# Side neighbours of the convolution tiles copied by ACT on their own partitions, corners taken straight from the stored projection

## The chip, the cores and the metric

One Trainium2 chip, one NeuronCore of it. The time is the device time of one execution of the whole program, in microseconds (us). Its engines are named as in the profile: PE (matrix multiply; PEld is its loading of weights), DVE (vector), ACT (scalar), POOL (GpSimd) and SP (which here only issues transfers); 16 DMA engines move data.

## The reference

The input x is 8 samples of 256 channels of 128 x 128 pixels. Layer 0, per sample: a 1 x 1 projection to 256 channels; a small network on its channel means chooses which channels to keep and three scales and shifts; relu; the first 128 channels go through depthwise convolutions of 3 x 3, 5 x 5 and 7 x 7 whose weights are shifted per sample; the 3 x 128 results are projected by 1 x 1 to 256 channels and x is added. Layer 1: a 1 x 1 projection to 16 maps, a two-dimensional Fourier transform, a gain per frequency that follows from the two strongest directions of the spectrum, the inverse transform, a 1 x 1 projection back to 256 channels, and the layer's own input added.

```
h    = relu(pw1 @ x + b);  w_i = dw_i * (1 + scale_i) + shift_i          # i: 3x3, 5x5, 7x7
y    = pw @ concat(dwconv(h[:128], w_3), dwconv(.., w_5), dwconv(.., w_7)) + x
out  = y + w_out @ ifft2(gain * fft2(w_in @ y))
```

## The kernel before, in words

Samples run one after the other; each has these stages. *A*: x comes in 32 chunks, is split into two f16 halves, and the projection is stored in `arena`. *B*: the small network, on tiny tiles, with the weights of the convolution. *C*: the depthwise convolutions as matrix products on tiles of 8 rows x 16 columns. *D*: the 1 x 1 projection and the sum. *E*: the transform. While sample n is in C, the last step of layer 1 for sample n - 1 is done in the same loop ("mix"): its block results are loaded from DRAM, two matmuls and two additions per chunk are made, and the output is stored. Sample 0 has a C without mix.

In `arena` the 128 partitions are the 8 x 16 pixels of a tile: partition = 16 * row + column. The free dimension is (block of 16 channels, tile column 0..7, tile row 0..15, high or low half, channel): a block is 8 runs of 512 elements. C goes through 8 blocks of 16 channels, so 128 channels per sample. A channel is 9 matmuls (`channel`, L1227): three passes, and in each one on the tile itself (`arena`), one on its upper and lower neighbours (`side`) and one on its left and right neighbours and corners (`ends`). `side` and `ends` hold, for one block, the neighbouring tiles' edge pixels on the partitions of those pixels: `side[i]` is the block moved by one tile row, `ends[i]` by one tile column, the corners by both; the corners lie on partitions that are half a tile width away from their own, so that one matmul takes edges and corners. There are two of each (i = 0, 1), for even and odd blocks. They are filled on POOL's queue (`load_side`, `load_corners`, L469 to L481) for block b + 2 as soon as block b's last channel is through PE, and PE waits for them at the second matmul of a block (L1230 to L1233).

Around it, in C: results lie in four PSUM tiles (`ps[0]` to `ps[3]`, channel mod 4). ACT copies each into one of four staging tiles `gst` (L583) once the transfer that last read that tile has landed (`g_out`); SP then issues the store to DRAM (`conv_out`, L364), and after every 4 channels the mix's transfers (`out<-yst` L328, `xr<-block_out` L321, `work<-enhanced` L315 and L316), in one queue in the order of the program. PE may be four channels ahead of ACT's copies. For every 4 channels PE gathers weights into PSUM (L1243), ACT copies them (`high_taps`, L576), DVE subtracts (L849) and spreads them into Toeplitz matrices (L853, L858), two buffers deep.

In B, ACT makes three tanh (L565 to L568), then two copies of the weights (L571), and from sample 1 on the last copies of the transform of the sample before (L627), for which PE waits (L1359).

Of the kernel before, what the change touches and what calls it, by code (L numbers as in the profile page):

```python
# [66 lines left out]
def build(nc, t):  # L67
    with ExitStack() as ctx:
# [149 lines left out]
        side_in = [sem(f"side_in{i}") for i in range(2)]  # L218
# [22 lines left out]
        XI1 = 16 * NCH // XSLOTS  # L241
        YI = 16 * NCH
        J4 = NCH // 4
        SIDE, ENDS = 32 * NCB // 2, 64 * PAD * NCB // 2

# [209 lines left out]
        @block.gpsimd  # L455
        def _(pool):
            PL = nc.gpsimd
            pool.sem_inc(glo_done, C2)
            for i in range(2):
                PL.memset(side[i][:, :], 0.0).then_inc(setup, 1)  # L460
                PL.memset(ends[i][:, :], 0.0).then_inc(setup, 1)
            pool.wait_ge(setup, SETUP)
            pool.sem_inc(passed["pool"], 1)

            def copy_columns(to, rows, i):
                for x in range(PAD):
                    pool.dma_start(to[x:x + P - TX + 1:TX, :], rows[x:x + P - TX + 1:TX, :]).then_inc(ends_in[i], 16)

            def load_side(b, i):  # L469

                rows = side[i][:, :].rearrange("p (x f) -> p x f", x=NTX)
                block = arena[:, bass.ds(b * BLK, BLK)].rearrange("p (x f) -> p x f", x=NTX)
                pool.dma_start(rows[P - PAD * TX:P, :, 2 * CB:STEP], block[P - PAD * TX:P, :, 0:RUN]).then_inc(side_in[i], 16)  # L473
                pool.dma_start(rows[0:PAD * TX, :, 0:RUN], block[0:PAD * TX, :, 2 * CB:STEP]).then_inc(side_in[i], 16)
                copy_columns(ends[i][TX - PAD:P, STEP:BLK], arena[TX - PAD:P, bass.ds(b * BLK, BLK - STEP)], i)
                copy_columns(ends[i][0:P, 0:BLK - STEP], arena[0:P, bass.ds(b * BLK + STEP, BLK - STEP)], i)

            def load_corners(i):

                copy_columns(ends[i][TX // 2 - PAD:P, STEP:BLK], side[i][TX - PAD:P, 0:BLK - STEP], i)  # L480
                copy_columns(ends[i][TX // 2:P, 0:BLK - STEP], side[i][0:P, STEP:BLK], i)  # L481

            def phase_c(n):
                pool.wait_ge(hi_done, n * NCH + NCH)
                pool.wait_ge(lo_done, n * NCH + (NCH + C2))
                pool.sem_inc(passed["pool"], 1)
                for i in range(2):
                    load_side(i, i)
                for i in range(2):
                    pool.wait_ge(side_in[i], n * SIDE + 32)  # L490
                    pool.sem_inc(passed["pool"], 1)
                    load_corners(i)
                with pool.Fori(0, NCB // 2 - 1) as jj:
                    for i in range(2):
                        pool.wait_ge(conv_ready, n * P + jj * (2 * CB) + ((i + 1) * CB + CY))
                        pool.sem_inc(passed["pool"], 1)
                        load_side(jj * 2 + (i + 2), i)
                        pool.wait_ge(side_in[i], n * SIDE + jj * 32 + 64)
                        pool.sem_inc(passed["pool"], 1)
                        load_corners(i)  # L500
# [13 lines left out]
        def _(act):  # L514
# [36 lines left out]
            def phase_a(n):  # L551
# [5 lines left out]
                for s in range(4):  # L557
                    relu_chunk(n, J4 - 1, s)
                    if s < 2:
                        high_input(n, J4 - 1, s + 2)  # L560

            def phase_b(n):

                act.wait_ge(fc_dve, n * FD + OFFSETS)
                S.activation(offt[:, :], off[:, :], ACT.Tanh).then_inc(fc_act, 1)  # L565
                act.wait_ge(fc_act, n * FA + 1)
                S.activation(th[:, 0:3], offt[:, 0:3], ACT.Tanh, scale=0.5).then_inc(fc_act, 1)
                S.activation(th[:, 3:6], offt[:, 3:6], ACT.Tanh).then_inc(fc_act, 1)  # L568
                for i in range(2):
                    act.wait_ge(fc_dve, n * FD + (ADDED + 1 + i))  # L570
                    S.copy(wtap[:, i * TAPS0:TAPS0 + i * (TAPS - TAPS0)], tap_sum[i]).then_inc(taps_high, 1)  # L571
# [3 lines left out]
                act.wait_ge(t_ready, n * NV + k + 1)  # L575
                S.copy(vhi[i], v_at).then_inc(v_high, 1)  # L576

            def conv_group(n, j, more):
                for g in range(4):
                    for s in range(4):  # L580
                        act.wait_ge(conv_ready, n * P + j * 16 + (4 * g + s + 1 + CY))
                        act.wait_ge(g_out[s], n * (16 * P // 4) + j * 64 + 16 * (g + 1))
                        S.copy(gst[s].rearrange("p (g e s) -> p g e s", e=2, g=GROUPS), conv_groups(ps[s][:, 0:OUT3]))\  # L583
                            .then_inc(conv_out, 1)
                        if s == 1 and (more or g < 2):
                            high_taps(n, j * 4 + (g + 2), g % 2)

            def phase_c(n):
                high_taps(n, 0, 0)
                high_taps(n, 1, 1)  # L590
                with act.Fori(0, J4 - 1) as j:
                    conv_group(n, j, True)
                conv_group(n, J4 - 1, False)

            def phase_d(n):

# [497 lines left out]
        def _(pe):  # L1094
# [119 lines left out]
            def channel(n, jj, i, c):  # L1214
# [310 lines left out]
```

## Time and profile before

| | us |
|---|---|
| median of 3 runs (lowest, highest) | 5118.72 (5115.02, 5121.70) |
| the profiled execution | 5123.4 |
| its span in the profile | 5121.6 |
| PE busy | 4395.5 (86%) |
| DVE busy | 2914.6 (57%) |
| ACT busy | 2155.8 (42%) |
| POOL busy | 1299.1 (25%) |

Busy shares are means over all stages. Matmuls are pipelined and their ends are modelled, so PE's share is not a share of its peak. 1.8 us of the profiled execution lie outside the span. The mean granted TensorE clock is 0.929.

### The profile page before, as it was taken

What the parts mean: (1) busy time and instruction counts of PE and PEld (TensorE: products, weight loads), DVE (VectorE), ACT (ScalarE), POOL (GpSimd) and SP (SyncE); (2) the same over time, 40 slices, a digit from 0 to 9 for tenths busy, and PEclk for the clock granted to TensorE, in tenths of its full rate; (3) what the DMA queues carried; (4) which work ended last, traced back from release to release, by engine and by line L of the source; (5) the groups of instructions that cost most, each with busy time, mean ns of one, the idle gap of its engine ahead of it and who ended that gap; (6) DMA issues with size and microseconds to landing.
All of it is one profiled execution on the core that took longest, in us unless ns stands there. A gap on an engine that the chain in (4) does not pass through costs nothing.

```text
span 5121.6 us, 106020 instructions
## 1 busy us (share of the span) xinstructions
PE 4395.5 (86%) x31816; PEld 3056.4 (60%) x31816; DVE 2914.6 (57%) x5667; ACT 2155.8 (42%) x4073; POOL 1299.1 (25%) x1160
## 2 busy tenths in 40 slices
PE   8789988899888998789977999889997799987963
PEld 4666566565665656656566555665566665665641
DVE  5762478525775257742677336782367723786233
ACT  5344443444434454343633445334453354533410
POOL 1235012350123402234022430225202151122510
PEclk9899999999989999899999999999998999998975
DMA  5579559994699847998479974899658996499938
GB/s 162 152 235 328 183 152 299 319 311 167 171 298 320 295 164 197 293 324 283 151 206 300 325 254 147 245 303 330 225 160 256 299 337 213 134 291 305 332 123 275
DMA packets 860391, 1263.11 MB, mean 247 GB/s; under 512 B 101742, under 2 KB 496287, under 8 KB 860096
## 3 DMA queue, kind: packets, MB, share of 16 engines
q1 hardware_dynamic: 823232, 1167.98, 68.9%
q0 software_dynamic: 36864, 91.31, 8.9%
q8 instruction: 172, 2.82, 0.2%
q14 instruction: 123, 1.01, 0.1%
HBM read 689.64 MB, written 478.15 MB: 228 GB/s over the span
## 4 chain that ended last, share of the span: by engine, by line
PE 51%; DVE 16%; SPq 9%; issue 8%; DMA 7%; ACT 2%; DVEq 1%; ACTq 0%
PE ps L1280 20%; PE ps L1290 8%; DMA conv_out<-work 6%; PE ps L1139 5%; DVE work L853 4%; PE ps L1123 3%; SPq L315 3%; DVE yst L878 3%; DVE work L858 2%; SPq L321 2%; PE ps L1108 2%; PE ps L1227 2%; PE ps L1146 2%; PE ps L1128 1%; PE ps L1312 1%
## 5 line engine op out<-in xcount | busy, mean ns | idle before, releaser
L1227 PE MATMUL ps<-work,arena 128*128 128x384 f16 x3072 | 1094.3, 356 | 343.3 <-ACT work L583 252.1
L583 ACT COPY work<-ps 128x384 f32<-128x384 f32 x1024 | 486.9, 488 | 1160.2 <-DMA conv_out<-work 976.1
L910 DVE SCALAR_TENSOR_TENSOR yst<-ps,xr 128x512 f32<-128x512 f32 x512 | 329.7, 686 | 1055.2 <-PE ps L1280 1006.1
L1227 PE MATMUL ps<-work,side 128*128 128x224 f16 x3072 | 838.0, 273 | 0.1
L1280 PE MATMUL ps<-work,pwh 128*128 128x512 f16 x3072 | 755.2, 383 | 67.7 <-issue 67.7
L1227 PE MATMUL ps<-work,ends 128*128 128x192 f16 x3072 | 792.3, 258 | 0.0
L1227 PEld LDWEIGHTS ps<-work,arena 128*128 (+1 forms) x3072 | 448.2, 146 | 486.6 <-issue 400.3
L853 DVE TENSOR_TENSOR work<-work,k_mask 128x2304 f16<-128x2304 f16 x512 | 691.4, 1350 | 3.9
L473 POOL DMA_DIRECT2D side<-arena x64 | 43.8, 684 | 2310.9 <-DVE arena L710 1357.2
L506 POOL TENSOR_TENSOR work<-work 128x1536 f16<-128x1536 f32 x128 | 396.9, 3101 | 658.6 <-ACT work L604 658.6
L1280 PEld LDWEIGHTS ps<-work,pwh 128*128 128x128 f16 x3072 | 303.5, 104 | 379.9 <-issue 79.7
L1290 PEld LDWEIGHTS ps<-k_winT,yst 128*128 128x128 f32 x4096 | 496.8, 192 | 35.6
L1227 PEld LDWEIGHTS ps<-work,ends 128*128 128x128 f16 x3072 | 447.8, 146 | 99.4 <-issue 38.6
L1290 PE MATMUL ps<-k_winT,yst 128*128 128x16 f32 x4096 | 474.5, 258 | 0.0
L506 POOL TENSOR_TENSOR work<-arena,work 128x1536 f16<-128x1536 f32 x128 | 397.0, 3102 | 289.8 <-ACT work L604 289.8
L1227 PEld LDWEIGHTS ps<-work,side 128*128 128x128 f16 x3072 | 460.1, 150 | 6.5 <-issue 6.0
L849 DVE TENSOR_TENSOR work<-psv,work 128x768 f16<-128x768 f32 x256 | 245.1, 958 | 304.3 <-ACT work L576 297.2
L701 DVE TENSOR_TENSOR work<-xr,work 128x512 f16<-128x512 f32 x512 | 329.6, 686 | 130.9 <-ACT work L535 129.5
L1139 PE MATMUL ps<-w1h,work 128*128 128x128 f16 x4096 | 395.3, 222 | 0.0
L1280 PE MATMUL ps<-work,pwl 128*128 128x512 f16 x1536 | 379.3, 384 | 0.0
L878 DVE TENSOR_TENSOR yst<-ps,xr 128x512 f32<-128x512 f32 x512 | 327.7, 681 | 90.6 <-PE ps L1210 71.5
L1139 PE MATMUL ps<-w1l,work 128*128 128x128 f16 x2048 | 363.4, 222 | 0.0
(185 smaller groups left out, 6591.1 us busy)
## 6 DMA issues: line engine op xcount, KB each, us to landing
xr<-in_x SPq DMA_DIRECT2D x512, 512.0 KB, 7.3
conv_out<-work SPq DMA_DIRECT2D x1024, 192.0 KB, 4.4
block_out<-yst SPq DMA_DIRECT2D x256, 512.0 KB, 5.6
xr<-block_out SPq DMA_DIRECT2D x256, 512.0 KB, 5.7
out<-yst SPq DMA_DIRECT2D x256, 512.0 KB, 4.5
arena<-conv_out SPq DMA_DIRECT2D x128, 768.0 KB, 7.9
work<-conv_out SPq DMA_DIRECT2D x120, 768.0 KB, 7.9
side<-arena POOLq DMA_DIRECT2D x128, 360.0 KB, 8.5
```

Of the source, the lines that this page charges most:

```text
L315: sp.dma_start(enh_in[i][0:2 * M, :], e_flat[:, px]).then_inc(e_in[i], 16)
L506: PL.tensor_tensor(glo[s % 2], gl[s], gh[s % 2], ALU.subtract).then_inc(glo_done, 1)
L583: S.copy(gst[s].rearrange("p (g e s) -> p g e s", e=2, g=GROUPS), conv_groups(ps[s][:, 0:OUT3]))\
L701: ins = V.tensor_tensor(low, xr_tiles(s)[:, h], high, ALU.subtract)
L849: V.tensor_tensor(vlo, v_at, vhi[i], ALU.subtract).then_inc(v_low, 1)
L853: V.tensor_tensor(toep[i][:, h, :, 0:T1].rearrange("p c (e f) -> p c e f", e=3), v.unsqueeze(2).to_broadcast([P, VCH, 3, VEL]), k["mask1"] ...
L878: ins = V.tensor_tensor(yst[g % 2][:, h, :], ps[4 + h][:, :], xr[g][:, h, :], ALU.add)
L910: ins = V.scalar_tensor_tensor(out=yst[g][:, h, :], in0=ps[2 * g + h][:, :], scalar=1.0 / (PW1_SCALE * PW_SCALE), in1=xr[s][:, h, :], op0= ...
L1139: mm = T.matmul(ps[2 + g][:, r * P:(r + 1) * P], part[g][:, h, r * P:(r + 1) * P], w[:, h, 0:P], start=False, stop=(r == ROWS - 1 and h == ...
L1227: return T.matmul(out, lhs, rhs, start=start, stop=stop, skip_group_check=True)
L1280: mm = T.matmul(ps[2 * g + h][:, :], w[:, q, h * P:(h + 1) * P], parts[d][:, 2 - q if g else q], start=(i == 0 and q == 0), stop=(i == 2 a ...
L1290: mm = T.matmul(ps[4 + g][:, r * M:(r + 1) * M], yst[g][:, h, r * P:(r + 1) * P], k["winT"][:, h, :], start=(h == 0), stop=(h == KH - 1))
```

## The change

`side` is filled by ACT: source and destination of an upper or lower neighbour lie on the same partitions, so four copies (`side_piece`, 64 partitions x 4 tile columns x 480 elements of f16 each) do per block what two DMAs did. They are made for the next block, one behind every fourth channel's copy; those of block 0 stand in B, behind the tanh. The corners are read from `arena` instead of `side`, by 12 DMAs of 3 partitions x 7 x 480 elements in place of 6 DMAs of 8 partitions x 3584 elements, and wait for nothing. PE waits for ACT's four copies instead of the two DMAs.

```diff
-        SIDE, ENDS = 32 * NCB // 2, 64 * PAD * NCB // 2
+        SIDE, ENDS = 4 * NCB // 2, 96 * PAD * NCB // 2
...
-            def load_side(b, i):
...
-                pool.dma_start(rows[P - PAD * TX:P, :, 2 * CB:STEP], block[P - PAD * TX:P, :, 0:RUN]).then_inc(side_in[i], 16)
-                pool.dma_start(rows[0:PAD * TX, :, 0:RUN], block[0:PAD * TX, :, 2 * CB:STEP]).then_inc(side_in[i], 16)
+            def load_ends(b, i):
+
                 copy_columns(ends[i][TX - PAD:P, STEP:BLK], arena[TX - PAD:P, bass.ds(b * BLK, BLK - STEP)], i)
                 copy_columns(ends[i][0:P, 0:BLK - STEP], arena[0:P, bass.ds(b * BLK + STEP, BLK - STEP)], i)
-
-            def load_corners(i):
-
-                copy_columns(ends[i][TX // 2 - PAD:P, STEP:BLK], side[i][TX - PAD:P, 0:BLK - STEP], i)
-                copy_columns(ends[i][TX // 2:P, 0:BLK - STEP], side[i][0:P, STEP:BLK], i)
+                corners = ends[i][:, :].rearrange("p (x f) -> p x f", x=NTX)
+                block = arena[:, bass.ds(b * BLK, BLK)].rearrange("p (x f) -> p x f", x=NTX)
+                for x in range(PAD):
+                    for up in range(2):
+                        r0, to, at = (TY - PAD, 2 * CB, 0) if up else (0, 0, 2 * CB)
+                        for left in range(2):
...
+                            n_p = (PAD - 1) * TX + 1
+                            pool.dma_start(corners[q0:q0 + n_p:TX, tx, to:to + RUN], block[p0:p0 + n_p:TX, sx, at:at + RUN])\
+                                .then_inc(ends_in[i], 16)
...
+            def side_piece(b, i, w):
+
+                rows = side[i][:, :].rearrange("p (x f) -> p x f", x=NTX)
+                block = arena[:, bass.ds(b * BLK, BLK)].rearrange("p (x f) -> p x f", x=NTX)
+                x = slice(w % 2 * (NTX // 2), (w % 2 + 1) * (NTX // 2))
+                p, to, at = (slice(P // 2, P), 2 * CB, 0) if w < 2 else (slice(0, P // 2), 0, 2 * CB)
+                S.copy(rows[p, x, to:to + RUN], block[p, x, at:at + RUN]).then_inc(side_done[i], 1)
+
             def phase_b(n):
...
                 S.activation(th[:, 3:6], offt[:, 3:6], ACT.Tanh).then_inc(fc_act, 1)
+                act.wait_ge(lo_done, n * NCH + (NCH + C2))
+                act.sem_inc(passed["act"], 1)
+                for w in range(4):
+                    side_piece(0, 0, w)
...
-            def conv_group(n, j, more):
+            def conv_block(n, jj, i, more):
                 for g in range(4):
                     for s in range(4):
...
+                    if more or i == 0:
+                        side_piece(jj * 2 + (i + 1), 1 - i, g)
...
-                        pe.wait_ge(side_in[i], n * SIDE + jj * 32 + 32)
-                        pe.wait_ge(ends_in[i], n * ENDS + jj * (64 * PAD) + 64 * PAD)
+                        pe.wait_ge(side_done[i], n * SIDE + jj * 4 + 4)
+                        pe.wait_ge(ends_in[i], n * ENDS + jj * (96 * PAD) + 96 * PAD)
```

On ACT in stage B, before (`work5` holds the weights, `xr1` and `yst` the sums of taps, `offt` and `th` the six offsets):

```order
L565 ACTIVATE offt<-off 128x6 [waits fc_dve]
L567 ACTIVATE th<-offt 128x3 [waits fc_act]
L568 ACTIVATE th<-offt 128x3
L571 CAST work5<-xr1 128x1152 [waits fc_dve]
L571 CAST work5<-yst 128x1920 [waits fc_dve]
```

and the same place in the changed kernel:

```order
L569 ACTIVATE offt<-off 128x6 [waits fc_dve]
L571 ACTIVATE th<-offt 128x3 [waits fc_act]
L572 ACTIVATE th<-offt 128x3
L564 COPY side0<-arena 64x4x480 [waits lo_done]
L564 COPY side0<-arena 64x4x480 x3
L579 CAST work5<-xr1 128x1152 [waits fc_dve]
L579 CAST work5<-yst 128x1920 [waits fc_dve]
```

The four copies now stand ahead of the two copies of the weights, and of all that ACT does behind those.

On ACT in C, a group of four channels of the changed kernel and the first copy of the next (`work2` holds the staging tiles, `psv` the gathered weights; before, the same rows stand there without L564):

```order
L591 COPY work2<-ps1 128x384 [waits g_out1,conv_ready]
L589 REGISTER_ALU
L591 COPY work2<-ps2 128x384 [waits g_out2,conv_ready]
L589 REGISTER_ALU
L591 COPY work2<-ps3 128x384 [waits g_out3,conv_ready]
L564 ISA
L564 COPY side1<-arena 64x4x480
L589 REGISTER_ALU
L590 REGISTER_ALU [waits conv_ready]
L591 COPY work2<-ps0 128x384 [waits g_out0]
```

A copy for the next block's `side` follows each fourth channel's copy; the fourth of them stands behind the block's last channel.

On POOL's queue in the loop of C, before:

```order
L473 ISA [waits conv_ready]
L473 DMA side0<-arena 48x8x480
L474 ISA
L474 DMA side0<-arena 48x8x480
...
L467 DMA ends0<-arena 8x3584
L498 REGISTER_ALU
L467 DMA ends0<-side0 8x3584 [waits side_in0]
L467 DMA ends0<-side0 8x3584 x5
```

and after (the two repeated rows stand there 6 and 12 times):

```order
L467 ISA [waits conv_ready]
L467 DMA ends0<-arena 8x3584
...
L483 ISA
L483 DMA ends0<-arena 3x7x480
...
L494 REGISTER_ALU
```

14 issues with a wait between them have become 18 without one.

## Rows read from the trace of the kernel before

**Rows 1.** Waits: engine, line, tile, then who; us in total, times, longest

```profile
ACT work L583 <- DMA conv_out<-work: 976.1, 319, 11.5
```

**Rows 2.** Stage C of samples 1 to 7, seven windows: sum and mean of them

```profile
sum 1592.00, PE 1297.36 PEld 1034.64 DVE 1285.75 ACT 548.03 POOL 320.66; mean PE 185.34 PEld 147.81 DVE 183.68 ACT 78.29 POOL 45.81
```

**Rows 3.** Sample 1, windows of blocks 0, 1, 6, 7 (columns in the first line)

```profile
core 0: us, PE busy (x) PEld busy (x) DVE busy (x) ACT busy (x) POOL busy (x), PEclk, DMA share, GB/s
742.60:766.60 24.00, 22.31 (x184) 18.13 (x184) 22.75 (x36) 9.57 (x19) 0.00 (x0) 0.93 0.88 282
766.60:798.10 31.50, 23.70 (x184) 18.93 (x184) 23.77 (x37) 10.28 (x22) 7.58 (x14) 0.84 0.97 283
...
914.30:945.30 31.00, 23.70 (x184) 18.85 (x184) 23.54 (x37) 10.24 (x21) 7.58 (x14) 0.89 0.98 291
945.30:968.20 22.90, 20.68 (x168) 16.90 (x168) 19.82 (x31) 8.29 (x18) 0.00 (x0) 1.00 0.89 301
```

**Rows 4.** Sample 0, windows of blocks 1 and 7, the same columns

```profile
192.30:214.70 22.40, 18.85 (x176) 17.00 (x176) 19.15 (x29) 10.39 (x21) 7.62 (x14) 1.00 0.75 206
...
329.00:348.40 19.40, 17.96 (x160) 16.25 (x160) 14.42 (x22) 9.05 (x19) 0.00 (x0) 1.00 0.57 189
```

**Rows 5.** POOL in time, start of sample 1's block 2: start, us, what, idle before

```profile
798.68 0.68 POOL L473 DMA_DIRECT2D side<-arena  x1 [18.47 <-PE ps L1227]
```

**Rows 6.** SP's queue in time: block 1 (first row), start of block 2

```profile
791.17 0.35 SPq L316 DMA_DIRECT2D work<-enhanced  x1
...
805.43 1.83 SPq L316 DMA_DIRECT2D work<-enhanced  x1
807.99 2.62 SPq L364 DMA_DIRECT2D conv_out<-work  x4
```

**Rows 7.** ACT in time there: copies of channel 15, then channels 0 and 4

```profile
797.91 0.48 ACT L583 COPY work<-ps 128x384 f32<-128x384 f32 x1 [0.37 <-PE ps L1227]
801.26 1.01 ACT L583 COPY work<-ps 128x384 f32<-128x384 f32 x2 [2.87 <-DMA conv_out<-work]
...
812.79 1.04 ACT L583 COPY work<-ps 128x384 f32<-128x384 f32 x2 [7.79 <-DMA conv_out<-work]
```

**Rows 8.** PE in time there: first matmul of channel 0 and of channel 8

```profile
798.11 0.38 PE L1227 MATMUL ps<-work,arena 128*128 128x384 f16 x1 [0.24 <-issue]
...
813.41 0.38 PE L1227 MATMUL ps<-work,arena 128*128 128x384 f16 x1 [4.09 <-ACT work L583]
```

**Rows 9.** Groups by line and shape: busy us, mean ns, idle before

```profile
L571 ACT CAST work<-yst 128x1920 f16<-128x1920 f32 x8 | 14.3, 1791 | 7.3 <-DVE yst L826 7.3
L571 ACT CAST work<-xr 128x1152 f16<-128x1152 f32 x8 | 9.2, 1152 | 22.1 <-DVE xr L826 22.1
L467 POOL DMA_DIRECT2D ends<-side x384 | 201.6, 530 | 333.2 <-DMA side<-arena 309.9 <-issue 23.3
```

**Rows 10.** POOL's DMA queue (packets, MB, share of 16 engines); its issues (KB each, us to landing)

```profile
q0 software_dynamic: 36864, 91.31, 8.9%
...
side<-arena POOLq DMA_DIRECT2D x128, 360.0 KB, 8.5
...
ends<-arena POOLq DMA_DIRECT2D x384, 56.0 KB, 7.6
ends<-side POOLq DMA_DIRECT2D x384, 56.0 KB, 3.8
```

**Rows 11.** ACT and PE in time, end of stage B of sample 1

```profile
717.94 0.19 ACT L568 ACTIVATE th<-offt 128x3 f32<-128x3 f32 x1
724.63 1.55 ACT L627 COPY work<-ps 128x512 f32<-128x512 f32 x3
726.24 0.80 PE L1359 MATMUL ps<-k_dft_fwd,work 128*128 128x128 f32 x2 [5.39 <-ACT work L627]
```

**Rows 12.** PE's idle time and its clock in sample 0: blocks 1, 2; a window

```profile
203.30 0.38 PE L1227 MATMUL ps<-work,arena 128*128 128x384 f16 x1 [1.47 <-ACT work L583]
226.78 0.51 PE L1227 MATMUL ps<-work,arena 128*128 128x384 f16 x1 [2.50 <-ACT work L583]
226.90:230.40 3.50, 3.50 (x17) 2.55 (x18) 2.29 (x3) 2.24 (x5) 1.44 (x3) 0.51 0.91 212
```

More of the change, by code:

```diff
@@ L217, in build @@
         v_ready, v_high, v_low = sem("v_ready"), sem("v_high"), sem("v_low")
-        side_in = [sem(f"side_in{i}") for i in range(2)]
+        side_done = [sem(f"side_done{i}") for i in range(2)]
         ends_in = [sem(f"ends_in{i}") for i in range(2)]
@@ L467, in copy_columns @@
                     pool.dma_start(to[x:x + P - TX + 1:TX, :], rows[x:x + P - TX + 1:TX, :]).then_inc(ends_in[i], 16)
-            def load_side(b, i):
-                rows = side[i][:, :].rearrange("p (x f) -> p x f", x=NTX)
-                block = arena[:, bass.ds(b * BLK, BLK)].rearrange("p (x f) -> p x f", x=NTX)
-                pool.dma_start(rows[P - PAD * TX:P, :, 2 * CB:STEP], block[P - PAD * TX:P, :, 0:RUN]).then_inc(side_in[i], 16)
-                pool.dma_start(rows[0:PAD * TX, :, 0:RUN], block[0:PAD * TX, :, 2 * CB:STEP]).then_inc(side_in[i], 16)
+            def load_ends(b, i):
                 copy_columns(ends[i][TX - PAD:P, STEP:BLK], arena[TX - PAD:P, bass.ds(b * BLK, BLK - STEP)], i)
                 copy_columns(ends[i][0:P, 0:BLK - STEP], arena[0:P, bass.ds(b * BLK + STEP, BLK - STEP)], i)
-            def load_corners(i):
-                copy_columns(ends[i][TX // 2 - PAD:P, STEP:BLK], side[i][TX - PAD:P, 0:BLK - STEP], i)
-                copy_columns(ends[i][TX // 2:P, 0:BLK - STEP], side[i][0:P, STEP:BLK], i)
+                corners = ends[i][:, :].rearrange("p (x f) -> p x f", x=NTX)
[4 more added lines that the diff above has]
+                        for left in range(2):
+                            p0 = r0 * TX + (TX - PAD + x if left else x)
+                            q0 = p0 + (-(TX // 2) if left else TX // 2)
+                            tx, sx = (slice(1, NTX), slice(0, NTX - 1)) if left else (slice(0, NTX - 1), slice(1, NTX))
+                            n_p = (PAD - 1) * TX + 1
+                            pool.dma_start(corners[q0:q0 + n_p:TX, tx, to:to + RUN], block[p0:p0 + n_p:TX, sx, at:at + RUN])\
+                                .then_inc(ends_in[i], 16)
             def phase_c(n):
@@ L487, in phase_c @@
                 for i in range(2):
[L488 to L492, printed above, removed]
+                    load_ends(i, i)
                 with pool.Fori(0, NCB // 2 - 1) as jj:
@@ L496, in phase_c @@
                         pool.sem_inc(passed["pool"], 1)
[L497 to L500, printed above, removed]
+                        load_ends(jj * 2 + (i + 2), i)
             def phase_d(n):
@@ L576, in high_taps @@
                 S.copy(vhi[i], v_at).then_inc(v_high, 1)
-            def conv_group(n, j, more):
+            def conv_block(n, jj, i, more):
                 for g in range(4):
                     for s in range(4):
-                        act.wait_ge(conv_ready, n * P + j * 16 + (4 * g + s + 1 + CY))
-                        act.wait_ge(g_out[s], n * (16 * P // 4) + j * 64 + 16 * (g + 1))
+                        act.wait_ge(conv_ready, n * P + jj * (2 * CB) + (i * CB + 4 * g + s + 1 + CY))
+                        act.wait_ge(g_out[s], n * (16 * P // 4) + jj * 128 + (i * 64 + 16 * (g + 1)))
                         S.copy(gst[s].rearrange("p (g e s) -> p g e s", e=2, g=GROUPS), conv_groups(ps[s][:, 0:OUT3]))\
                             .then_inc(conv_out, 1)
-                        if s == 1 and (more or g < 2):
-                            high_taps(n, j * 4 + (g + 2), g % 2)
+                        if s == 1 and (more or i == 0 or g < 2):
+                            high_taps(n, jj * 8 + (i * 4 + g + 2), g % 2)
+                    if more or i == 0:
+                        side_piece(jj * 2 + (i + 1), 1 - i, g)
             def phase_c(n):
@@ L590, in phase_c @@
                 high_taps(n, 1, 1)
-                with act.Fori(0, J4 - 1) as j:
-                    conv_group(n, j, True)
-                conv_group(n, J4 - 1, False)
+                with act.Fori(0, J4 // 2 - 1) as jj:
+                    for i in range(2):
+                        conv_block(n, jj, i, True)
+                for i in range(2):
+                    conv_block(n, J4 // 2 - 1, i, False)
             def phase_d(n):
```

## The prediction

> **What bounds the kernel now.** I first read the list of waits for the tiles that the change touches. ACT's copy of a channel's result waits 976 us in all for the store that last read its staging tile [rows 1]. These waits lie in stage C, so I cut C into windows. With mix it takes 1592.0 / 7 = 227.4 us per sample [rows 2].
>
> Cut by block, it falls into two kinds. Blocks 1 to 6 of sample 1 take (945.30 - 766.60) / 6 = 29.8 us each; blocks 0 and 7 take 24.0 and 22.9 [rows 3]. The reader should look at POOL's column there: the slow blocks hold its 14 issues, the fast ones none, since the neighbours of blocks 0 and 1 are fetched ahead of C and nothing is left to fetch during block 7. I call them loaded and free blocks. In loaded blocks the DMA engines are full (share 0.97 to 0.98 in the rows shown), in free ones not (0.88, 0.89), while PE and DVE do the same work in both: DVE is busy 22.75 us of 24.0 in block 0 and 23.77 of 31.5 in block 1. Over all seven samples a loaded block takes (227.4 - 24.0 - 22.9) / 6 = 30.1 us. Sample 0, without mix, shows the same in small: (329.00 - 192.30) / 6 = 22.8 us per loaded block, 19.4 for block 7, at a DMA share of 0.75 and 0.57 [rows 4].
>
> The chain inside one loaded block says how a full DMA stops PE. POOL issues the loads when the last channel of the block before is done, at 798.68 [rows 5]. SP's queue works in order. An issue that took it 0.35 us before the loads takes 1.83 now, so that the stores of channels 0 to 3 go out from 807.99 on [rows 6]. ACT's copy of channel 0 was made at 801.26, but that of channel 4, into the same staging tile, waits 7.79 us until 812.79 [rows 7], and PE, four channels ahead, stands still 4.09 us before channel 8 [rows 8]. So stage C with mix is bound by DMA traffic in 6 x 7 = 42 loaded blocks, and only by PE and DVE, nearly equal, in free ones.
>
> **What the change does, part by part.**
>
> *Less traffic.* POOL's queue holds 8.9% of the 16 engines over the span: 456 us, or 7.1 us for each of 64 blocks [rows 10]. Of its 91.3 MB, 128 side transfers of 360 KB make 47.2 and two times 384 `ends` transfers of 56 KB make 44.0. By bytes a block's side costs 3.7 us of all 16 engines, its old corners (half the `ends`) 1.7. The new corners are 12 x 3 x 7 x 960 B = 0.24 MB per block, 1.2 us by bytes. If each cost instead as much as a 56 KB transfer (1.7 / 6 = 0.29 us), they would cost 3.4. I take 1.2, since their runs are those of the side transfers and 20 KB each is far below 56 KB, and keep 3.4 as a bound. A loaded block then loses 3.7 + 1.7 - 1.2 = 4.2 us of DMA work, at least 2.0. In the row a 56 KB transfer's share is 0.29 us though it lands after 3.8 to 7.6, because many overlap. The Trainium skill (DMA: Bandwidth & Descriptors, Rules for kernel authors) warns that transfers under 64 KB pay mostly overhead, and its table (Bandwidth) has 0.68 us for 4 KB and 0.95 for 64 KB. An estimate from those, 0.73 us x 12 = 8.8 us per block, would turn the saving into a loss of about 3 us; the trace's 0.29 for 56 KB does not agree with it.
>
> *POOL.* 18 issues of 0.53 us [rows 9] take 9.5 us and no wait. With the longest of the median landings, 8.5 us [rows 10], the last is there after 18 us, within any block. They go out at POOL's pace, so the burst at the start of a block, which delayed SP, is thinner too. POOL has nothing else in C.
>
> *ACT's copies.* A copy of 1920 f32 to f16 takes 1.79 us [rows 9]; I take that for 1920 f16 elements. 256 of them are 458 us of ACT time. Per block that is 7.2 us on top of some 10, of 24 or more: ACT does not become the bound, and a copy delayed inside a block has PE's lead of four channels as cover.
>
> *The wait at a block's start.* Here there is no cover. The fourth copy stands behind channel 15's. That copy starts at 797.91 and takes 0.48 [rows 7]; the piece would end at 800.18. PE's second matmul of the block would run at 798.11 + 0.38 = 798.5 [rows 8], so it waits 1.7 us, 7 times per sample. In a loaded block I let it cost nothing: ACT's copy of channel 0 sits 2.87 us until 801.26 for its staging tile anyway [rows 7], and channel 0 would be ready about then. Without that cover it costs 1.7.
>
> *A loaded block with mix after.* DMA: 30.1 - 4.2 = 25.9 us if the engines stay full. PE and DVE: a free block 7 takes 22.9, plus 0.9 for the two gatherings of weights that it lacks (PE is busy 18.85 against 17.96 in sample 0 [rows 4]), plus 1.7, together 25.5. The two are close, so the DMA will not be quite full; I add 0.5 and take 26.4. That is 3.7 us less, x 42 = -155 us.
>
> *Free blocks.* Block 7 pays the 1.7 in seven samples: +12 us. Block 0 has no such wait.
>
> *Sample 0.* PE and DVE need 18.85 and 19.15 us in a loaded block [rows 4]. With 0.2 for gaps and the wait, 21.0 instead of 22.8: six times, -11, and +1.7 for block 7. The clock should hold: the wait leaves PE idle some 1.7 us. An idle time of 1.47 us in block 1 left the granted clock at 1.00 (2.4 GHz) [rows 4, 12]; one of 2.50 was followed by 3.5 us at 0.51, the lower level of 1.2 GHz, hence a loss of about 1.7 us of work [rows 12]. If the waits also cost that, sample 0 and the seven blocks 7 lose 24 us more.
>
> *Stage B.* Four copies, 7.2 us, are put behind the tanh that ends at 718.13, so until 725.3. Behind them come both copies of the weights, 1.15 + 1.79 [rows 9], until 728.2, and only then the copies of L627, which ran at 724.63 and for whose end PE was already waiting (5.39 us idle) [rows 11]. So C starts 3.6 us later; ACT's idle time before L571 covered the other half. What is late next is PE's last transform step and with it the weights of block 0. Sample 0 has no L627, but DVE's use of the weights moves alike; I count eight times, +29 us.
>
> **Sum.** -155 + 12 - 9 + 29 = -123 us. The profiled execution took 5123.4 us, so 5000; it lay 4.7 us above the median of the three runs, so I predict **4996 us**.
>
> **Rivals.**
>
> *The wait is not hidden in loaded blocks.* For it speaks that PE, DVE and DMA are then within 2 us of one another, with two weight buffers and four staging tiles between them. A block takes 25.9 + 1.7 = 27.6, and the gain is 2.5 x 42 = 105: 5046 us. The dear corners (28.1 per block) end nearby, at 5067.
>
> *The DMA leaves the path.* If the thinner burst no longer delays SP at all and free blocks hide half of the wait in waits of their own, a loaded block takes 23.8 + 0.8 = 24.6: -231 + 6 - 9 + 25 = -209, so 4910 us. For it speaks that in sample 0, with the DMA idle a quarter of the time, the stall comes all the same: there the burst does it.
>
> *Slower: SP's order, not the traffic, is the limit.* If the stores stay late because SP's queue runs in order behind the mix, the relief is nothing, and 56 waits of 1.7 plus 29 us in B are added: 5243 us. It decides below a relief of (95 + 29) / 48 = 2.6 us per loaded block. Against it: the free blocks have the same order and the same mix, and no such stall.
>
> *Slower by POOL.* If each of POOL's issues had to wait for a DVE instruction, four more would make the loads late and PE would wait for `ends` instead. The issues average 0.53 us beside a DVE that is busy nearly all the time [rows 3, 9], so I give it almost nothing, in the chance below. The Trainium skill (SBUF — State Buffer, SBUF: two separate sides) describes such a lock of the port that both use; the trace does not show it here.
>
> **How the numbers follow.** Forecast 0.50, wait not hidden 0.25, DMA off the path 0.15, slower by either mechanism 0.06, gains and losses cancelling 0.04. Runs before differ by up to 0.13%, so 0.2% (10 us) is about what can be told from no change. Faster 0.90, same 0.04, slower 0.06. The range reaches most of the way to the case of the DMA off the path and past the dear corners: 4915 to 5080 us.
>
> **What would show it.** C with mix at about 24 + 6 x 26.4 + 24.6 = 207 us, its blocks 1 to 6 even with the others at a DMA share just below 1; the wait of ACT for stores far below 976 us and the idle time before channel 8 gone; a new wait of PE for L564 of about 1.7 us at block starts; ACT's busy time near 2156 + 458 = 2614 us; POOL's queue near 37 MB; 3.6 us more in B. I would be wrong if blocks 1 to 6 kept near 30 us, if PE waited for `ends`, or if a piece took much more or less than 1.79 us.

## The result: 4970.7 us, faster

The changed kernel takes 4970.74 us (median of 4 runs, 4970.07 to 4975.88) against 5120.21 before on the same chip: a ratio of 0.971, 95% interval 0.9696 to 0.9724. Predicted were 4996 us and a range of 4915 to 5080. The profiled spans are 4968.7 and 5121.6 us, 152.9 less where 123 were predicted.

The waits that the prediction spoke of, of ACT and of PE, in the same view as [rows 1] (us in total, times, longest):

```profile
ACT work L591 <- DMA conv_out<-work: 196.8, 156, 3.7
```

```profile
PE ps L1239 <- ACT side L564: 89.5, 56, 2.5
...
PE ps L1371 <- ACT work L639: 60.8, 8, 8.6
```

ACT's wait for stores has gone from 976 to 197 us. The new wait of PE at a block's start is there, 7 in each of 8 samples, 1.6 us on average. The third row is stage B: 38.6 us in the same view before.

Stage C with mix, seven windows as in [rows 2], and sample 1 block by block as in [rows 3] (all blocks but 4 and 5):

```profile
sum 1419.20, PE 1262.00 PEld 1018.05 DVE 1289.43 ACT 897.03 POOL 434.96; mean PE 180.29 PEld 145.44 DVE 184.20 ACT 128.15 POOL 62.14
```

```profile
core 0: us, PE busy (x) PEld busy (x) DVE busy (x) ACT busy (x) POOL busy (x), PEclk, DMA share, GB/s
738.40:762.90 24.50, 23.79 (x184) 18.89 (x184) 22.30 (x35) 15.61 (x24) 0.00 (x0) 0.88 0.86 271
762.90:789.30 26.40, 22.88 (x185) 18.39 (x185) 23.94 (x37) 16.93 (x26) 10.38 (x19) 0.94 0.99 314
789.30:814.70 25.40, 22.78 (x185) 18.43 (x185) 23.49 (x37) 16.90 (x25) 10.34 (x18) 0.93 1.00 313
814.70:840.40 25.70, 21.58 (x184) 17.45 (x184) 23.53 (x37) 17.28 (x26) 10.35 (x18) 1.00 0.99 322
...
891.00:919.10 28.10, 23.19 (x184) 18.49 (x184) 23.65 (x36) 17.75 (x27) 9.82 (x18) 0.94 0.95 294
919.10:943.10 24.00, 22.09 (x168) 17.76 (x168) 20.02 (x32) 10.54 (x19) 0.00 (x0) 0.93 0.84 288
```

C with mix fell by (1592.0 - 1419.2) = 172.8 us. Over all samples a loaded block takes 25.7 us (before 30.0 by the same cut), a free block 7 takes 23.7 (before 23.0). The DMA engines are still full in the loaded blocks: the share is 0.99 to 1.00 in the first three. They carry 313 to 322 GB/s there, more than before.

Sample 0, blocks 1, 2 and 7, as in [rows 4]:

```profile
194.50:215.20 20.70, 18.44 (x176) 16.93 (x176) 19.20 (x29) 17.00 (x25) 10.36 (x18) 1.00 0.59 183
215.20:237.60 22.40, 20.07 (x176) 17.89 (x176) 19.17 (x29) 17.05 (x25) 10.35 (x18) 0.92 0.53 167
...
320.50:340.10 19.60, 17.64 (x160) 16.14 (x160) 14.32 (x21) 10.37 (x19) 0.00 (x0) 1.00 0.54 181
```

A loaded block without mix takes 21.0 us on average, 22.4 where the clock fell. The whole of sample 0's C went from 176.6 to 166.1 us.

The start of block 2 of sample 1, on POOL, SP, ACT and PE, in place of [rows 5 to 8] (start, us, what, idle before):

```profile
789.29 3.27 POOL L467 DMA_DIRECT2D ends<-arena  x6 [14.78 <-PE ps L1239]
792.71 7.80 POOL L483 DMA_DIRECT2D ends<-arena  x12 [0.15 <-issue]
```

```profile
794.31 1.60 SPq L316 DMA_DIRECT2D work<-enhanced  x1
796.64 2.50 SPq L364 DMA_DIRECT2D conv_out<-work  x4
```

```profile
789.20 1.80 ACT L564 COPY side<-arena 64x1920 f16 x1
792.74 0.48 ACT L591 COPY work<-ps 128x384 f32<-128x384 f32 x1 [1.74 <-PE ps L1239]
```

```profile
789.25 0.38 PE L1239 MATMUL ps<-work,arena 128*128 128x384 f16 x1 [0.72 <-ACT work L591]
791.31 0.29 PE L1239 MATMUL ps<-work,side 128*128 128x224 f16 x1 [1.68 <-ACT side L564]
...
792.35 0.53 PE L1239 MATMUL ps<-work,arena 128*128 128x384 f16 x1
```

The piece behind channel 15 ends at 791.0 and PE's second matmul follows at 791.31. The stores of channels 0 to 3 go out 7.4 us after POOL's first issue (before 9.3), and ACT's copy of channel 0 now waits for PE, no longer for its staging tile. SP's slow issue, 1.60 us, is still there. In the last row a matmul that takes 0.33 us at 2.4 GHz takes 0.53: after the 1.68 us of idle the granted clock fell to 0.50, the lower level of 1.2 GHz, as the window behind it shows (columns as above, the clock is the third last number):

```profile
792.10:795.40 3.30, 3.30 (x22) 2.60 (x21) 2.69 (x6) 1.12 (x3) 2.90 (x6) 0.50 0.96 261
```

New work, by groups (busy us, mean ns, idle before) and by queue (packets, MB, share; KB each, us to landing), as in [rows 9, 10]:

```profile
L564 ACT COPY side<-arena 64x1920 f16 x192 | 344.7, 1795 | 3.5
L467 POOL DMA_DIRECT2D ends<-arena x384 | 209.1, 547 | 2290.1 <-DVE arena L722 1360.8 <-PE ps L1239 899.3 <-issue 27.5
L483 POOL DMA_DIRECT2D ends<-arena x768 | 453.4, 591 | 42.4 <-issue 7.7
```

```profile
q0 software_dynamic: 49152, 37.87, 3.6%
...
ends<-arena POOLq DMA_DIRECT2D x384, 56.0 KB, 3.8
ends<-arena POOLq DMA_DIRECT2D x768, 19.7 KB, 3.8
```

POOL's queue takes 3.6% of 4968.7 us, 2.8 us per block (7.1 before). The 64 copies for blocks 0 and 7, which are written outside the loop, stand in a group of their own with 1791 ns. In stage B of sample 1, in place of [rows 11]:

```profile
710.45 6.99 ACT L564 COPY side<-arena 64x1920 f16<-64x1920 f16 x4
...
720.09 1.53 ACT L639 COPY work<-ps 128x512 f32<-128x512 f32 x3
```

```profile
721.68 0.80 PE L1371 MATMUL ps<-k_dft_fwd,work 128*128 128x128 f32 x2 [8.62 <-ACT work L639]
```

### The profile page after: what moved, and what is told of

Same layout as the page of the kernel before. It is cut to its first block, busy times and chain, and to the rows that moved or that the text cites. A ratio compares the mean times of both kernels' runs of the same rounds, so it can differ in the third digit from the quotient of the medians.

```text
span 4968.7 us, 107018 instructions
## 1 busy us (share of the span) xinstructions
PE 4360.4 (88%) x31816; PEld 3041.2 (61%) x31816; DVE 2919.8 (59%) x5667; ACT 2603.8 (52%) x4329; POOL 1470.2 (30%) x1416
## 3 DMA queue, kind: packets, MB, share of 16 engines
q1 hardware_dynamic: 823232, 1167.98, 70.4%
q14 instruction: 131, 1.07, 0.1%
## 4 chain that ended last, share of the span: by engine, by line
PE 58%; DVE 13%; issue 12%; DMA 6%; ACT 4%; SPq 3%; POOL 2%; DVEq 1%; ACTq 0%; POOLq 0%
PE ps L1292 19%; PE ps L1302 9%; PE ps L1239 6%; PE ps L1151 6%; DMA conv_out<-work 4%; PE ps L1135 3%; DVE work L865 3%; PE ps L1120 2%; ACT side L564 2%; PE ps L1158 2%; PE ps L1140 2%; DVE work L870 2%; DVE yst L890 2%; PE ps L1324 1%; DVE work L713 1%
## 5 line engine op out<-in xcount | busy, mean ns | idle before, releaser
L1239 PE MATMUL ps<-work,arena 128*128 128x384 f16 x3072 | 1071.7, 349 | 111.2 <-DVE work L870 72.7
L1239 PE MATMUL ps<-work,side 128*128 128x224 f16 x3072 | 828.7, 270 | 89.5 <-ACT side L564 89.5
L467 POOL DMA_DIRECT2D ends<-arena x384 | 209.1, 547 | 2290.1 <-DVE arena L722 1360.8
L1292 PE MATMUL ps<-work,pwh 128*128 128x512 f16 x3072 | 755.3, 383 | 68.1 <-issue 65.6
L483 POOL DMA_DIRECT2D ends<-arena x768 | 453.4, 591 | 42.4 <-issue 7.7
L564 ACT COPY side<-arena 64x1920 f16 (+1 forms) x256 | 457.9, 1794 | 4.5
L616 ACT CAST work<-work 128x1536 f16<-128x1536 f32 x128 | 188.4, 1472 | 379.7 <-PE ps L1292 242.0
## 6 DMA issues: line engine op xcount, KB each, us to landing
conv_out<-work SPq DMA_DIRECT2D x1024, 192.0 KB, 4.1
```

The costliest lines, as they stand in the source:

```text
L483: pool.dma_start(corners[q0:q0 + n_p:TX, tx, to:to + RUN], block[p0:p0 + n_p:TX, sx, at:at + RUN])\
L564: S.copy(rows[p, x, to:to + RUN], block[p, x, at:at + RUN]).then_inc(side_done[i], 1)
L1292: mm = T.matmul(ps[2 * g + h][:, :], w[:, q, h * P:(h + 1) * P], parts[d][:, 2 - q if g else q], start=(i == 0 and q == 0), stop=(i == 2 a ...
```

## The experiments

Each ratio below is to runs of the kernel before on the same chip (medians 5120.94 to 5128.81 us), with its 95% interval. "Against the changed kernel" is the difference of two ratios times 5120 us, uncertain by some 10 us.

### Each half of the change alone

*e4_corners*: only the corners are taken from `arena`; `side` comes by its two DMAs, as before (edit against the changed kernel, cut).

```diff
-            def side_piece(b, i, w):
+            def load_side(b, i):
...
+                pool.dma_start(rows[P - PAD * TX:P, :, 2 * CB:STEP], block[P - PAD * TX:P, :, 0:RUN]).then_inc(side_in[i], 16)
+                pool.dma_start(rows[0:PAD * TX, :, 0:RUN], block[0:PAD * TX, :, 2 * CB:STEP]).then_inc(side_in[i], 16)
```

> The kernel before with the corners alone changed: 12 DMAs from the projection, no wait for side; side itself still by two DMAs per block. Theory T (bytes through the full DMA engines set a loaded block's time): 1.7 - 1.2 = 0.5 us less per loaded block, 42 of them, about 5099 us against 5120. Theory U (the stall comes from the burst at a block's start, of which the two side transfers are the larger part): no change or a little worse, since the corners now come in the same burst, 5120 to 5140 us.

*e5_side*: only the side copies by ACT; the corners by 6 DMAs from `side`, which wait for them.

```diff
+                copy_columns(ends[i][TX // 2 - PAD:P, STEP:BLK], side[i][TX - PAD:P, 0:BLK - STEP], i)
+                copy_columns(ends[i][TX // 2:P, 0:BLK - STEP], side[i][0:P, STEP:BLK], i)
...
+                        pool.wait_ge(side_done[1 - i], n * SIDE + jj * 4 + (4 + 4 * i))
+                        load_corners(1 - i)
```

> The side copies by ACT alone; the corners still come by 6 transfers from side, which now wait for ACT's fourth copy. Theory A (the change pays because both halves come together: corners read from the projection let the loads go out without waiting for side): the corners can only start when ACT's last piece is done, so at a block's start PE waits 1.7 us for the piece, then 6 issues of 0.53 and a landing of 3.8 us, 8.7 us in all, which is hidden by nothing. C with mix then takes about 250 us per sample, sample 0's C about 216, stage B the same +30: some 5346 us. Rival B (the saved 3.7 us of side traffic is what counts, and part of the wait lies in time in which the stores are behind anyway): about 5200 us, or below 5124 if the whole of it is hidden.

Both halves alone are slower than before: e4 1.0111 (1.0092 to 1.013, 5184.98 us), e5 1.072 (1.07 to 1.074, 5489.28 us). Together they are 2.9% faster.

In e4 POOL's queue moves fewer bytes than before, 85.06 MB, and takes more time of the engines, 9.1% or 7.4 us per block; a loaded block takes 1320.8 / 42 = 31.4 us (POOL's queue, then blocks 1 to 6 of seven samples):

```profile
q0 software_dynamic: 61440, 85.06, 9.1%
```

```profile
sum 1320.80, PE 987.36 PEld 784.77 DVE 989.28 ACT 422.11 POOL 485.98; mean PE 141.05 PEld 112.11 DVE 141.33 ACT 60.30 POOL 69.43
```

So the corners taken from `arena` bring nothing by their bytes; beside the side transfers they cost. Only part of the cost is engine time: the queue takes 0.3 us more per block, the loaded block 1.4. The DMA engines are less full, at 0.95 to 0.98 over blocks 1 to 6 of a sample where they had 0.99 to 1.00 before (sample 4, before and e4):

```profile
2638.60:2821.20 182.60, 140.53 (x1104) 111.11 (x1104) 141.33 (x217) 59.98 (x122) 46.28 (x84) 0.91 0.99 295
```

```profile
2658.60:2850.80 192.20, 141.71 (x1104) 112.47 (x1105) 141.29 (x217) 60.71 (x121) 69.45 (x120) 0.86 0.95 278
```

In e5 the traffic is small, but the wait stands where nothing covers it. Start of block 1 of sample 1, on POOL and on PE, and the block's window (its DMA share is 0.77):

```profile
813.66 3.19 POOL L467 DMA_DIRECT2D ends<-side  x6 [43.58 <-ACT side L566]
```

```profile
823.24 0.38 PE L1241 MATMUL ps<-work,side 128*128 128x224 f16 x1 [11.55 <-DMA ends<-side]
```

```profile
811.30:846.60 35.30, 22.82 (x185) 18.37 (x185) 23.84 (x37) 17.52 (x26) 6.38 (x12) 0.81 0.77 234
```

PE stands still 11.55 us at this block's start. A loaded block takes 35.4 us, close to the 23.7 that it needs without any loads or copies (e8 below) plus such a wait. My 5346 us had the price of the wait too low (8.7 us), and the rival's cover does not exist. What the corners from `arena` are worth beside ACT's copies is thus this wait, not their bytes.

### Is it engine time, or the burst?

*e6_paced*: e4 with the side transfers cut in 8 and released through the block; nearly the same bytes.

```diff
+                        for q in range(4):
+                            pool.wait_ge(conv_ready, n * P + jj * (2 * CB) + ((i + 1) * CB + CY + 2 + 3 * q))
+                            load_side(jj * 2 + (i + 2), i, slice(2 * q, 2 * q + 2))
```

> As e4 (the kernel before with the corners from the projection), but each block's side is fetched by eight transfers of 90 KB, two at a time, released when channel 2, 5, 8 and 11 of the block in progress is done, instead of two of 360 KB at its start. The bytes are those of e4. Theory T (bytes through full DMA engines set a loaded block's time): no better than e4, 5185 us or more. Theory U (the burst at a block's start holds up SP's issues and the stores of channels 0 to 3): the stall before channel 8 goes, loaded blocks 26 to 27.5 us, so about 4970 to 5030 us.

Measured 0.98 (0.9784 to 0.9817): 159 us below e4 at the same 85 MB. That is within theory U's range, though its loaded blocks are longer than it had, and theory T is out. The queue takes less engine time, a loaded block 1176.7 / 42 = 28.0 us, and PE's wait for ACT's copies is 126.5 us in all, against 333.9 in e4:

```profile
q0 software_dynamic: 73728, 85.09, 7.3%
```

```profile
sum 1176.70, PE 963.57 PEld 765.66 DVE 989.27 ACT 406.29 POOL 621.97; mean PE 137.65 PEld 109.38 DVE 141.32 ACT 58.04 POOL 88.85
```

*e7_noloads* leaves out, from the changed kernel, the loads of edges and corners for blocks 2 to 7; *e8_floor* leaves out ACT's side copies as well.

```diff
-                with pool.Fori(0, NCB // 2 - 1) as jj:
-                    for i in range(2):
...
-                        load_ends(jj * 2 + (i + 2), i)
```

> The changed kernel without POOL's transfers in the loop of C: ends holds blocks 0 and 1 throughout, so edges left and right and corners of blocks 2 to 7 are left out; everything else stays, ACT's copies too. Theory T: 2.8 us of DMA work per loaded block go, and the blocks fall to what PE, DVE and the wait allow, 24.0 to 24.6, so 42 x 1.1 to 1.7 = 45 to 70 us less, 4900 to 4925 us. Theory U: little burst is left in the changed kernel, so little can be gained: 4950 to 4971 us.

> The changed kernel with neither POOL's loads in the loop (edges and corners of blocks 2 to 7 left out) nor ACT's side copies (left out everywhere, PE waits for none). Against the same without the loads but with the copies (4893 us by ratio 0.955) it tells what ACT's copies cost when DMA is out of the way. Theory C0 (the copies cost only in stage B, 3.6 us per sample, and the block-start wait is free): 4893 - 30 = 4863 us. Rival C1 (each of 56 block starts also costs its 1.6 us): 4893 - 30 - 56 x 1.6 = 4773 us.

e7: 0.955 (0.9534 to 0.9566), 4892.73 us, just below the range of its theory T. e8: 0.9467 (0.9452 to 0.9482). The seven windows of C with mix, e7 and then e8:

```profile
sum 1354.70, PE 1228.29 PEld 1000.15 DVE 1287.25 ACT 901.17 POOL 0.00; mean PE 175.47 PEld 142.88 DVE 183.89 ACT 128.74 POOL 0.00
```

```profile
sum 1326.70, PE 1211.38 PEld 987.66 DVE 1285.90 ACT 556.19 POOL 0.00; mean PE 173.05 PEld 141.09 DVE 183.70 ACT 79.46 POOL 0.00
```

The remaining loads cost 64.5 us of C with mix. The copies cost 28.0 us there once the loads are gone, 0.6 for each of 49 block starts (0.3 in the four shortest samples of e7, 190.9 to 192.0 us against 189.5), so neither of the two expectations of e8 (4863 and 4773 us) is met: without DMA pressure the wait is not free, but far from its full 1.6. By profiled spans (4899.6 and 4845.1) the copies cost 54.5 us: these 28.0, 7.8 in sample 0's C (165.0 against 157.2), and 18.7 outside C, which leaves stage B. By the ratios it is 42 us in all, so the figures from the spans are rather too high. In e8 loaded blocks take 23.7 us with DVE at 183.70 / 189.5 of the time: that is the floor of DVE.

Together, loaded blocks against POOL's engine time per block, a mean over all 64 (us):

| kernel | POOL's queue | loaded block |
|---|---|---|
| e4 | 7.4 | 31.4 |
| before | 7.1 | 30.0 |
| e6 | 5.7 | 28.0 |
| changed | 2.8 | 25.7 |
| e7 | 0 in the loop | 24.2 |

From before to the changed kernel 4.3 us of engine time give 4.3 us of the block. From 2.8 down to 0 only 1.5 of 2.8 come back, since DVE's floor is near. The bytes alone do not give the first column: e4 and e6 differ by 1.7 us at equal bytes. The rows agree in their order, not in the size of each step: before to e4 0.3 us of the queue go with 1.4 of the block, e4 to e6 1.7 with 3.4. The first column is also measured, not set, and the time of a queue's packets may hold what the other traffic does to them. So engine time and the stall of the burst were not separated between e4 and e6; only the changed kernel and e7 take transfers away.

*e11_best*, *e12_paced* ask whether pacing pays on top of the change too; their expectations and results stand at the end.

### The wait at a block's start, and where ACT's copies stand

*e2_first* puts each copy behind the first of four channels, so that PE finds all four made; *e9_nopause* moves only the fourth, behind channel 13; *e10_pause* has three behind channels 0, 4, 8 and keeps the fourth behind 15. The copy moves into the loop over the four channels, under one of these conditions:

```diff
-                    if more or i == 0:
+                        if s == 0 and (more or i == 0):                   # e2_first
+                        if s == (3, 3, 3, 1)[g] and (more or i == 0):     # e9_nopause
+                        if s == (0, 0, 0, 3)[g] and (more or i == 0):     # e10_pause
```

> The changed kernel with each side copy behind the first of four channels instead of the fourth, so that the last one stands behind channel 12 and PE has nothing to wait for at a block's start. Theory H (in loaded blocks with mix the DMA engines are the limit and hide the wait): only sample 0 and the blocks 7 gain, 14 waits of 1.7 us, 24 us, so 4947 us; blocks 1 to 6 stay at 25.4 to 26. Theory P (the wait is paid at each of 56 block starts): 95 us, so 4876 us, and blocks 1 to 6 near 24.

> The changed kernel with the first three side copies where they are (behind channels 3, 7, 11) and the fourth behind channel 13, so that PE does not wait at a block's start, as in e2 (5044 us), but the copies of channels 1 to 3 of a group are not held up, except those of channels 14 and 15. Theory V (the wait at a block's start keeps PE from running ahead into the loads' burst and so costs nothing or helps): slow like e2, 5010 to 5044 us. Theory C (e2 was slow since the side copy stood between the copies of channels 0 and 1 and so held up three stores and the mix's transfers behind them in SP's queue): as the changed kernel or better, 4945 to 4971 us.

> The changed kernel with the first three side copies behind channels 0, 4 and 8 (the place of e2) and the fourth behind channel 15, so that PE waits at a block's start as in the changed kernel. Theory V: as the changed kernel, 4965 to 4985 us. Theory C: three of e2's four delays are there, so 5020 to 5044 us.

e2: 0.9838 (0.982 to 0.9856), 66 us slower than the changed kernel. e10: 0.9856 (0.984 to 0.9873), 75 slower. e9: 0.9729 (0.9713 to 0.9745), about 10 slower. ACT's wait for stores in e2, e10 and e9, against 196.8 us:

```profile
ACT work L591 <- DMA conv_out<-work: 543.7, 210, 7.2
```

```profile
ACT work L591 <- DMA conv_out<-work: 370.2, 172, 5.4
```

```profile
ACT work L591 <- DMA conv_out<-work: 408.0, 237, 5.4
```

Block 2 of sample 1 in e2 and in e10:

```profile
787.60:815.70 28.10, 22.01 (x185) 17.53 (x185) 23.79 (x37) 17.42 (x27) 10.37 (x18) 1.00 0.93 288
```

```profile
803.30:829.90 26.60, 22.95 (x184) 18.44 (x184) 23.47 (x37) 16.75 (x25) 10.36 (x18) 0.94 0.96 306
```

What e2 was to settle, the price of the wait, it did not: it has no such wait and is slower. e10 shows why. It has the wait and is as slow, so the loss comes from the copies between the first and the second channel of a group. There they delay the next three copies of results, hence the group's stores and the mix transfers behind them in SP's queue, and also `high_taps` behind the second channel; the DMA engines run at 0.93 and 0.96, no longer full. ACT's wait for stores does not order the losses: e9 has 408.0 us of it and loses 10, e10 has 370.2 and loses 75. PE's waits for DVE's work on the weights say more: L870 spreads them, L861 subtracts, and PE's next gathering waits for it (e10; the changed kernel has 72.7 and 19.0 in the same view):

```profile
PE ps L1239 <- DVE work L870: 121.6, 103, 3.6
PE psv L1255 <- DVE work L861: 40.2, 42, 4.2
```

They grow by 48.9 + 21.2 = 70 us, PE's wait for ACT's copies of results by 12 (50.3 against 37.9), and its wait for `side` falls by 11: together nearly the 75. That points to `high_taps`, on whose copy DVE's work waits. In e2 both kinds grow alike, by 83 and 84 us, and the 89.5 of `side` go. No run moved `high_taps` alone.

e9 moves a single copy. With mix it takes away two thirds of the wait at a block's start, 1.58 to 0.51 us on average, not all of it:

```profile
PE ps L1239 <- ACT side L564: 24.3, 36, 1.6
```

The moved copy holds up those of channels 14 and 15 instead, and PE's waits for weights and for results grow by 44 and 40 us. So C with mix gains nothing (1438.2 / 7 = 205.5 against 202.7 us per sample), and its loaded blocks take 26.3 us. Sample 0, where no DMA pressure covers the wait, gains 7.5 us (158.6 against 166.1). What the pause alone costs in a loaded block with mix e9 does not show.

### Stage B

*e1_early* moves block 0's four copies: in sample 0 ahead of the three tanh, later one ahead of each of four earlier copies of the transform (the edit for the later samples).

```diff
...
                 for g in range(5):
+                    if g:
+                        first_side(n, g - 1)
                     columns_back(n - 1, g)
```

> The changed kernel with block 0's four side copies taken out of their place behind the tanh and put where ACT stands idle earlier in stage B (sample 0: ahead of the tanh; later samples: one ahead of each of the second to fifth copy of the columns). Theory A (those copies hold up what follows in B): C starts 3 to 3.6 us earlier in each sample, 25 to 29 us in all, so 4942 to 4946 us against 4970.7. Theory B (the time behind the tanh is hidden by what PE does there): no change, 4971 us.

Measured 0.9652 (0.9634 to 0.9671), some 30 us below the changed kernel by ratios, 21.1 by profiled spans (4947.6). PE's wait is back where it was before the change:

```profile
PE ps L1377 <- ACT work L641: 39.0, 8, 5.5
```

So most of the 30 us lost in B, 21 to 30 by the two measures, is the order on ACT. *e3_both*, e1 and e2 together:

> Both edits together: the early copies in B and the side copy behind the first of four channels. If the two gains lie in different stages they add: 4918 us by theory H, 4849 us by theory P.

It gave 0.9794 (0.9778 to 0.981), 23 us below e2: the gain of e1 adds, the loss of e2 too.

### A version that beats both, and one that should have

*e11_best* is e1 plus e9's fourth copy in sample 0 alone. *e12_paced* adds to it corners released in three steps.

```diff
+                        last = 1 if g == 3 and isinstance(n, int) else 3
+                        if s == last and (more or i == 0):
+                            side_piece(jj * 2 + (i + 1), 1 - i, g)
```

```diff
+                        for x in range(PAD):
+                            pool.wait_ge(conv_ready, n * P + jj * (2 * CB) + ((i + 1) * CB + CY + 3 * x + 4))
+                            load_corners(jj * 2 + (i + 2), i, [x])
```

> The two edits that helped, together: block 0's copies moved to earlier places in B (4949 us alone), and in sample 0 alone, where no store or mix transfer hangs on ACT's order as it does later, the fourth piece behind channel 13 instead of behind channel 15, so that PE does not wait at a block's start there (it took 7.5 us off sample 0). If the two add, 4949 - 7.5 = 4942 us, ratio 0.9637. Rival: the second is lost again because the first of sample 1's work follows behind something else; 4949.

> As the one before it, and a block's 12 corner transfers are released in three steps (4 each, after channels 4, 7 and 10 of the block in progress) instead of in one burst at its start. Same transfers, same bytes. Theory T (what a loaded block costs is the time of the 16 DMA engines, which are already at a share of 1.0): no change, about 4942 us. Theory U (the burst itself costs: it delays SP's issues and makes each transfer dearer, as when the 8 side transfers were spread over a block, which gave 162 us at the same bytes): POOL's queue takes less engine time, loaded blocks fall by up to 1 us each, 4900 to 4925 us.

e11: 0.9638 (0.9624 to 0.9652), 4934.31 us, the fastest that does all the work; the step from e1 lies within the intervals, but its sample 0 took 158.4 us in C, as in e9. e12: 0.97 (0.9682 to 0.9717), 32 us slower than e11, which neither expectation had. Its queue takes no less (3.8% against 3.7%), so the saving of theory U is not there, and PE waits longer at the blocks' starts, in e11 and then e12:

```profile
PE ps L1246 <- ACT side L564: 80.9, 52, 2.7
```

```profile
PE ps L1254 <- ACT side L572: 115.6, 50, 3.5
```

ACT's copy of channel 15 starts 1.04 us after its channel is done, in place of 0.29 (means of 49 block starts with mix), and the last piece stands behind it, so PE's pause grows from 1.63 to 2.35 us. 0.72 x 49 = 35 us is about what C with mix lost (1448.5 against 1414.2 us), but the loss is not spread like that: the 42 loaded blocks lost 0.5 us each (26.2 against 25.7), the seven blocks 7 2.2 us (25.6 against 23.4). PE also ran longer at the lower clock. In four of the seven samples the granted clock of C is 0.89 to 0.92; in e11 all have 0.94 or 0.95 (sample 6 in e11 and in e12):

```profile
3718.60:3920.10 201.50, 177.74 (x1456) 143.95 (x1456) 184.10 (x281) 127.77 (x185) 62.14 (x108) 0.95 0.97 310
```

```profile
3733.80:3944.60 210.80, 187.83 (x1456) 150.10 (x1456) 184.25 (x281) 128.29 (x185) 62.15 (x108) 0.89 0.92 296
```

What the longer pause and the clock cost was not separated, and why late corners delay ACT's last copies stays open.

## Why the prediction was right, and where it was off

- **DMA bounds the loaded blocks: right.** 4.2 us less DMA work was predicted per block, 4.3 measured, and the block fell by as much at a DMA share of 0.99 to 1.00 over blocks 1 to 6 of each sample, so the rival of the DMA off the path is out. e4, e6 and e7 follow POOL's engine time in their order, not in the size of each step.
- **The mis-sized term** is the loaded block after: "the DMA will not be quite full; I add 0.5 and take 26.4". The engines did stay full, and the block takes 25.7. The 42 blocks gave 179 us in place of 155 (1260.7 against 1081.4 in all), which is 24 of the 30 by which the sum fell short (-153 against -123); 5 more lie in the free blocks. The other bound, 25.5 us for PE and DVE, was too high as well: it held the wait of 1.7 in full, and e7, without the loads but with the wait, takes 24.2.
- **Price of the corners: right in sum, wrong in its reason.** 2.9 us of queue time per block were predicted, 2.8 measured. The Trainium skill (DMA: Bandwidth & Descriptors, "Why small descriptors are slow (HBM only)") says that copies inside SBUF do not pay the price of small pieces; the 2.8 us for 18 transfers agree. But a fixed price by bytes does not hold: the same corners made the queue dearer in e4. The Trainium skill (DMA: Bandwidth & Descriptors, Queues, rings and completion order) has each DMA engine take turns between queues, packet by packet, which would let a burst and the stores lengthen each other; the 9.1% and 7.3% of e4 and e6 fit that, but no run here shows it. SP's queue, with the same 823232 packets in both, took 68.1% and 69.7% of the spans, 3530 and 3504 us, so on its side the difference is under 1%.
- **The wait at a block's start: right in size and place.** 1.7 us predicted, 1.6 measured. It is largely covered in loaded blocks with mix: they take 25.7 us, and the rival at 27.6 is out. e9 adds little to this, since other waits of PE took the place of the one it shortened. Without the loads the copies cost 0.3 to 0.6 us per block start (e7 against e8).
- **"The clock should hold": wrong.** An idle time of some 1.6 us is often followed by a lower clock: by the trace's clock records a stretch at half clock lies at 36 of the 49 block starts with mix and at 1 of the 7 in sample 0, where the 1.47 us of [rows 12] had left it at 1.00. It cost little in the loaded blocks, bound by DMA (25.4 us at a clock of 0.93, 25.7 at 1.00), and 1.7 us in the one of sample 0 (22.4 against 20.7). Over the whole span the clock rose all the same, from 0.929 to 0.936.
- **Free blocks:** block 7 pays 0.7 instead of 1.7 us with mix, and 0.3 in sample 0. PE stood idle there for 2.2 and 1.4 us before the change [rows 3, 4], which can take up part of the wait; no run tested it.
- **Sample 0:** loaded blocks at 21.0 us as predicted; -10.5 us against -9.
- **Stage B:** -152.9 + 172.8 + 10.5 leaves +30.4 us outside C, against +29; PE's wait there grew by 22 of them, and e1 shows the cause.
- **Rivals on the slow side:** SP's late issue stays (1.60 us) but costs far less than before. POOL's issue takes 591 ns for a corner against 530 assumed, and PE never waits for `ends`.

## What to carry to other kernels

Where a full set of DMA engines ends the block, count the engine time of a queue per block, not its bytes, and set a floor by the next engine; it gave the direction here, not always the amount. Two halves of a change can each lose and together win: moving the copy to another engine paid here only once what depended on it no longer waited for it. A copy put on an in-order engine costs by what stands next behind it there; try its place before its size.

## What was not expected of the hardware

The same 85 MB cost 9.1% of the DMA engines as a burst of 20 transfers at a block's start (e4), and 7.3% where the side's part was cut in 8 and spread over the block (e6): 159 us of time. Whether the smaller pieces or the spreading did it was not separated. Fewer bytes in more, smaller transfers (85.06 against 91.31 MB) took more engine time, 9.1% against 8.9%. Pacing is no rule, though: released late in the block, 12 corner transfers took about the same engine time, and the kernel 32 us more.
